# The second batch's projections made in the opening, attention sums saved partly by ScalarE, and later loads of the fourth group

**Trace summary.** How to read it: one execution, slowest core, us unless ns; L and a number is a source line. 1 busy time by engine, 2 the same in 40 slices (tenths; PEclk the granted TensorE clock), 3 DMA queues, 4 the chain that set the end, 5 groups by cost and what they waited for, 6 DMA issues and landing times.

```text
span 774.9 us, 19725 instructions
## 1 busy us (share of the span) xinstructions
PE 733.5 (95%) x7245; PEld 207.7 (27%) x7245; DVE 661.6 (85%) x733; ACT 621.9 (80%) x1199; POOL 219.5 (28%) x344
## 2 busy tenths in 40 slices
PE   8499999999999999999999999999999999999996
PEld 4012222222232223222232222323232222222324
DVE  6678989899899998899899898989899998999314
ACT  4016988898888898899988898898988888889872
POOL 3300130614122350364123260364013310332212
PEclk9669999999999999999999999999999999999999
DMA  3626000034445000134436000134336000110010
GB/s 129 140 44 153 7 9 7 23 79 89 88 81 141 8 6 8 37 77 91 89 76 141 12 7 8 34 76 95 75 67 132 19 9 7 36 31 5 4 28 14
DMA packets 40832, 42.30 MB, mean 55 GB/s; under 512 B 17488, under 2 KB 27600, under 8 KB 40736
## 3 DMA queue, kind: packets, MB, share of 16 engines
q1 hardware_dynamic: 40736, 41.05, 24.3%
HBM read 21.00 MB, written 18.19 MB: 51 GB/s over the span
## 4 chain that ended last, share of the span: by engine, by line
PE 75%; DVE 11%; issue 5%; ACT 4%; DMA 4%; SPq 1%; POOL 0%; POOLq 0%; DVEq 0%; ACTq 0%
PE pv_bank L536 29%; PE score_bank L499 27%; PE score_bank L545 13%; DVE neg_max L967 8%; ACT probs L816 3%; PE row_bank L518 3%; DMA stacked_max<-max_row 1%; PE pv_bank L632 1%; DMA recips_kept<-head_sums 1%; DMA q_op<-stacked_max 1%; DVE stats L848 0%; PE pv_bank L721 0%; PE score_bank L656 0%; PE score_bank L587 0%; DVE rest L892 0%
## 5 line engine op out<-in xcount | busy, mean ns | idle before, releaser
L967 DVE TENSOR_REDUCE neg_max<-row_bank 128x1 f32<-128x1024 f32 x512 | 601.6, 1216 | 66.8 <-PE row_bank L518 62.3
L816 ACT ACTIVATE probs<-score_bank 128x512 f32<-128x512 f32 x1024 | 550.4, 597 | 81.0 <-issue 59.4
L518 PE MATMUL row_bank<-k_op,q_op 51*128 51x512 bf16 x1024 | 317.4, 391 | 16.8 <-DMA k_op<-stacked_kb 8.3
L499 PE MATMUL score_bank<-q_op,k_op 54*128 54x512 bf16 x1024 | 311.2, 382 | 13.3 <-ACT probs L816 8.7
L536 PE MATMUL pv_bank<-probs,v_cur 128*32 128x256 f32 (+1 forms) x2840 | 292.9, 484 | 1.4
L499 PEld LDWEIGHTS score_bank<-q_op,k_op 54*128 54x128 bf16 x1024 | 67.5, 93 | 296.6 <-ACT probs L816 261.0
L536 PEld LDWEIGHTS pv_bank<-probs,v_cur 128*32 128x32 f32 x2840 | 56.3, 107 | 137.9 <-issue 92.1
L518 PEld LDWEIGHTS row_bank<-k_op,q_op 51*128 51x128 bf16 x1024 | 64.0, 94 | 44.3 <-DVE neg_max L967 32.5
L1045 POOL CAST max_parts<-neg_max 128x16 bf16<-128x16 f32 x32 | 6.3, 196 | 210.4 <-DVE neg_max L967 210.4
L1086 POOL TENSOR_TENSOR pre_ln<-y_raw,x_b 128x128 f32<-128x128 f32 x28 | 12.8, 458 | 150.9 <-ACT y_raw L799 150.7
L773 ACT ACTIVATE max_row<-pv_bank 128x128 bf16<-128x128 f32 x32 | 9.0, 283 | 31.8 <-PE pv_bank L601 31.4
(11 more groups left out here) (128 smaller groups left out, 379.7 us busy)
## 6 DMA issues: line engine op xcount, KB each, us to landing
k_op<-stacked_k SPq DMA_DIRECT2D x32, 192.0 KB
q_op<-stacked_q SPq DMA_DIRECT2D x30, 192.0 KB
stacked_q<-q_parts SPq DMA_DIRECT2D x15, 192.0 KB, 2.3
stacked_k<-k_parts SPq DMA_DIRECT2D x15, 192.0 KB, 3.0
xT<-x_t SPq DMA_DIRECT2D x4, 512.0 KB, 5.0
resid_in<-x SPq DMA_DIRECT2D x8, 256.0 KB, 3.1
stacked_q<-q_parts SPq DMA_DIRECT2D x15, 128.0 KB, 2.7
stacked_k<-k_parts SPq DMA_DIRECT2D x15, 128.0 KB, 3.1
```

The costliest lines, as they stand in the source:

```text
L499: nc.tensor.matmul(bank[:], k_op[rows, 2 * g + pair, c * P:(c + 1) * P], q_op[rows, 2 * g + pair, qh * HALF:(qh + 1) * HALF], start=True, ...
L518: mm = nc.tensor.matmul(half_of(bank, kh), q_op[r:r + KB, 2 * g + pair, q0:q0 + P], half_of(k_op[r:r + KB, 2 * g + pair], kh), start=True, ...
L816: nc.scalar.activation(probs[:, c % PROBS_RING, hh, :], bank[:], ACT.Exp).then_inc(S["score_read"], 1)
L967: nc.vector.tensor_reduce(neg_max[:, unit % 2, hh, t:t + 1], bank[:], AX_X, ALU.max, negate=True).then_inc(S["row_read"], 1)
```

**Timings so far.**

- time, three runs: 777.52, 779.09, 781.0; median 779.09 us
- profiled execution: 776.69 us, span 774.9 us, mean granted clock 0.98
- TensorE matmul busy: 733.5 us (95%)
- VectorE busy: 661.6 us (85%)
- ScalarE busy: 621.9 us (80%)
- GpSimd busy: 219.5 us (28%)
- granted clock in slices of 19.4 us: 9669999..., 1.0 is 2.4 GHz
- chain that ended last: TensorE 75%, VectorE 11%, issue 5%, ScalarE 4%, DMA 4%

**Reference program.**

```python
# x: (4, 1024, 128), 16 heads of 8; per batch
q = split(x @ Wq.T + bq);  k = split(x @ Wk.T + bk);  v = split(x @ Wv.T + bv)
q_stp = q @ Wqs.T + bqs
cross_kv = jnp.cross(k @ Wks.T + bks, v @ Wvs.T + bvs, axis=-1)
scores = (einsum('bhqd,bhkd->bhqk', q, k) + einsum('bhqc,bhkc->bhqk', q_stp, cross_kv)) * temp
out = einsum('bhqk,bhkd->bhqd', softmax(scores, -1), v)
x = layernorm(x + out @ Wo.T + bo)
x = layernorm(x + relu(x @ W1 + b1) @ W2 + b2)
```

**Change tried.** The opening is cut in two segments: the projections and loads of the first batch, and `leading`, the ten steps of two maxima tiles each. `x_early` loads the second batch's x as soon as the first batch's projections have read `xT`. The jobs `q`, `ac`, `bd_staged` and `k` of the second batch go from the first batch's steps into `leading` (`PROJECT_AHEAD`), `kbias` and `v` to steps 0, 1 and 2 of the first batch, where twelve products of zeros stood. Twenty products of zeros follow the opening's `v`; two or four stand in each of the first eight leading steps; the three and the ten behind the maxima go. For ten of the units ScalarE copies `pv_bank` into `attn`, where VectorE did. The load of the fourth group in the next batch goes from step 4 to step 12. The hunks that give the segments names and pass them along are cut.

```diff
--- before.py
+++ after.py
@@ -26,7 +26,7 @@
 KS = KB + 3
 
 
-FIRST_WARMING, WHILE_SPLIT, WARMING, KEEPING_WARM, WHILE_NORM = 8, 3, 10, 4, 8
+FIRST_WARMING, WHILE_LOADED, KEEPING_WARM, WHILE_NORM = 8, 20, 4, 8
 C3 = 3 * H
 CR = 64 + C3
 VW = 32
@@ -66,6 +66,7 @@
     "store_part": {"stored0": 16 * 3},
     "load_part": {"loaded0": 16 * 2},
     "load_late": {},
+    "x_early": {"x": 16},
     "store_kb": {"kb_stored": 32},
     "stage_v": {"staged": 1},
     "max_split": {"max_split": 1, "pool_step": 3},
@@ -122,6 +123,7 @@
 PROBS_RING = 4
 MAX_ROWS_AT = 11
 MAX_AT = 16
+SAVED_BY_ACT = {"first": (0, 1, 2, 3), "middle": (-1,), "last": (-1, 0, 3, 4)}
 PE_JOBS = ("q", "ac", "bd_staged", "k", "kbias", "v", "wo_staged", "x1T", "ffn1", "ffn2_staged", "norm_most")
@@ -184,17 +186,17 @@
            (3, 10): [("k", 0)], (4, 0): [("k", 1)], (4, 4): [("k", 2)], (4, 8): [("k", 3)], (4, 10): [("split", 1)],
            (4, 12): [("kbias", 0)], (4, 13): [("split", 2)], (4, 15): [("store", 0), ("store_kb", 0)],
            (5, 0): [("v", 0)], (5, 8): [("v", 1)], (5, 12): [("store", 1)], (6, 12): [("store", 2)], (7, 12): [("store", 3)]}
-PROJECT_ALONE = {(0, 0): [("x_load", 0)], (1, 0): [("q", 0)], (1, 4): [("q", 1)], (1, 8): [("ac", 0)], (1, 9): [("split", 0)],
-                 (1, 12): [("ac", 1)], (2, 0): [("bd_staged", 0)], (2, 4): [("bd_staged", 1)], (2, 8): [("k", 0)], (2, 12): [("k", 1)],
-                 (3, 0): [("k", 2)], (3, 4): [("k", 3)], (3, 8): [("kbias", 0)], (3, 9): [("split", 1)], (3, 13): [("split", 2)],
-                 (4, 0): [("v", 0)], (4, 4): [("v", 1)], (4, 15): [("store", 0), ("store_kb", 0)], (5, 12): [("store", 1)],
-                 (6, 12): [("store", 2)], (7, 12): [("store", 3)]}
+PROJECT_AHEAD = {2: [("q", 0)], 3: [("q", 1)], 4: [("ac", 0)], 5: [("ac", 1)], 6: [("bd_staged", 0)], 7: [("bd_staged", 1)],
+                 8: [("max_split", 0), ("k", 0), ("max_rows", 0)], 9: [("k", 1), ("k", 2), ("k", 3)]}
+PROJECT_ALONE = {(0, 0): [("kbias", 0)], (0, 1): [("v", 0)], (0, 2): [("v", 1)], (1, 9): [("split", 0)],
+                 (2, 9): [("split", 1)], (3, 9): [("split", 2)], (4, 15): [("store", 0), ("store_kb", 0)],
+                 (5, 12): [("store", 1)], (6, 12): [("store", 2)], (7, 12): [("store", 3)]}
 PROJECT_FIRST = [("q", 0), ("ac", 0), ("split_first", (0, 0)), ("prepare", 0), ("bd", 0), ("ac", 1), ("bd", 1), ("k", 0),
                  ("k", 1), ("k", 2), ("k", 3), ("kbias", 0), ("split_first", (1, 0)), ("split_first", (1, 1)),
                  ("split_first", (2, 0)), ("prepare_late", 0), ("q", 1), ("split_late", 0), ("store_part", (0, 0)),
                  ("load_part", (0, 0)), ("store_part", (1, 0)), ("store_part", (1, 1)), ("store_kb", 0), ("load_part", (1, None)),
-                 ("load_kb", 0), ("store_part", (0, 1)), ("store", 1), ("load_late", 0), ("load", 1), ("load_kb", 1),
-                 ("v", 0), ("v", 1), ("stage_v", 0), ("stage_v", 1), ("stage_v", 2), ("stage_v", 3)]
+                 ("load_kb", 0), ("x_early", 1), ("store_part", (0, 1)), ("store", 1), ("load_late", 0), ("load", 1), ("load_kb", 1),
+                 ("v", 0), ("v", 1), ("warm", WHILE_LOADED), ("stage_v", 0), ("stage_v", 1), ("stage_v", 2), ("stage_v", 3)]
 
 
 class Step:
@@ -237,13 +239,11 @@
                 jobs.append(("max_split", u + 1))
             if s == MAX_ROWS_AT and chained:
                 jobs.append(("max_rows", u + 1))
-            if not tail_before and u == 0 and s < 3:
-                jobs.append(("warm", KEEPING_WARM))
             if not tail_before and u == 0 and 3 <= s < TILES:
                 jobs.append(("warm_beside", KEEPING_WARM // 2))
             if tail_before and (u, s) == (0, 2):
                 jobs.append(("stage_v", -1))
-            if tail_before and (u, s) == (0, 4):
+            if tail_before and (u, s) == (0, 12):
                 jobs += [("load", -1), ("load_kb", -1)]
             if s == 1 and u % GROUPS and (u < GROUPS or project_next):
                 jobs.append(("gather", divmod(u - 1, GROUPS)))
@@ -277,11 +277,17 @@
 
 
 def opening_steps():
-    steps = [Step(jobs=[("weights", 0), ("x_load", 0)] + PROJECT_FIRST)]
+    return [Step(jobs=[("weights", 0), ("x_load", 0)] + PROJECT_FIRST)]
+
+
+def leading_steps():
+
+    steps = []
     for step in range(OPENING_STEPS):
-        chain = [("max_split", 0), ("warm", WHILE_SPLIT), ("max_rows", 0)] if step == TILES else []
-        steps.append(Step(maxima=max_tiles(2 * step, 2 * step + 2), jobs=chain))
-    steps[-1].jobs.append(("warm_on", WARMING))
+        jobs = list(PROJECT_AHEAD.get(step, []))
+        if step < TILES:
+            jobs.append(("warm", KEEPING_WARM // 2 if jobs else KEEPING_WARM))
+        steps.append(Step(maxima=max_tiles(2 * step, 2 * step + 2), jobs=jobs))
     for g in (2, 3):
         steps[-1].jobs += [("store", g), ("load", g), ("load_kb", g)]
     return steps
...
@@ -327,34 +333,22 @@
 
 
 def build(nc, x, x_t, w, out):
-    opening = Segment(opening_steps())
-    first = Segment(batch_steps(True, False))
-    middle = Segment(batch_steps(True, True))
-    last = Segment(batch_steps(False, True))
-    closing = Segment(closing_steps())
+    opening, leading = Segment("opening", opening_steps()), Segment("leading", leading_steps())
+    first, middle = Segment("first", batch_steps(True, False)), Segment("middle", batch_steps(True, True))
+    last, closing = Segment("last", batch_steps(False, True)), Segment("closing", closing_steps())
     loops = BATCH - 2
-
-    def start_of(segment, i=0):
-
-        before = {opening: [], first: [opening], middle: [opening, first], last: [opening, first] + [middle] * loops,
-                  closing: [opening, first] + [middle] * loops + [last]}[segment]
-        base = {n: sum(s.total[n] for s in before) for n in NAMES}
-        if segment is middle:
-            base = {n: i * middle.total[n] + base[n] if middle.total[n] else base[n] for n in NAMES}
-        segment.base = base
+    order = [opening, leading, first] + [middle] * loops + [last, closing]
+
+    def start_of(segment, n):
+
+        segment.base = {name: sum(s.total[name] for s in order[:n]) for name in NAMES}
         segment.opening, segment.closing = segment is opening, segment is closing
-        segment.batch = {opening: -1, first: 0, middle: i + 1, last: BATCH - 1, closing: BATCH}[segment]
+        segment.batch = max(n - 2, 0)
 
     def program(eng, emit):
 
-        for segment in (opening, first):
-            start_of(segment)
-            emit(segment)
-        for i in range(loops):
-            start_of(middle, i)
-            emit(middle)
-        for segment in (last, closing):
-            start_of(segment)
+        for n, segment in enumerate(order):
+            start_of(segment, n)
             emit(segment)
 
     def wait(eng, sem, count):
@@ -599,7 +593,7 @@
                         wait(pe, S["max_split"], seg.after("max_split", ("max_split", i)))
                         for hh in range(GH):
                             mm = nc.tensor.matmul(pv_bank[VW * hh:VW * (hh + 1), 0:P], max_parts[:, hh, :], ident_b[:],
-                                                  start=seg.opening, stop=True, skip_group_check=True)
+                                                  start=seg is leading, stop=True, skip_group_check=True)
                         mm.then_inc(S["max_turned"], 1)
                     elif kind == "last_values":
                         wait(pe, S["score_read"], seg.base["score"])
@@ -815,6 +809,10 @@
                             alone(act)
                             nc.scalar.activation(probs[:, c % PROBS_RING, hh, :], bank[:],
                                                  ACT.Exp).then_inc(S["score_read"], 1)
+                    if step.finished is not None and step.finished in SAVED_BY_ACT[seg.name]:
+                        wait(act, S["pv_done"], seg.after("pv", step.pv))
+                        qh, g = divmod(step.finished % UNITS, GROUPS)
+                        nc.scalar.activation(attn[:, qh, g, :], pv_bank[:], ACT.Identity).then_inc(S["attn_saved"], 1)
                     for kind, i in step.jobs:
                         job(kind, i)
@@ -966,7 +964,7 @@
                         alone(dve)
                         nc.vector.tensor_reduce(neg_max[:, unit % 2, hh, t:t + 1], bank[:], AX_X, ALU.max,
                                                 negate=True).then_inc(S["row_read"], 1)
-                    if step.finished is not None:
+                    if step.finished is not None and step.finished not in SAVED_BY_ACT[seg.name]:
                         wait(dve, S["pv_done"], seg.after("pv", step.pv))
                         alone(dve)
                         qh, g = divmod(step.finished % UNITS, GROUPS)
@@ -1146,6 +1144,12 @@
                         alone(sp)
                         sp.dma_start(xT[:].unsqueeze(1), x_t[bass.ds(seg.batch + 1, 1)].rearrange("b d t -> d b t"))\
```

(12 more changed lines are left out.)

**Outcome.** New time over old: 0.9839, so faster.

The changed kernel takes 766.44 us (764.33 to 766.86), the kernel before on the same chip 778.37 us (777.52 to 781.0). The ratio is 0.9839, 95% interval 0.9811 to 0.9867: 12 us faster. The profiled executions differ by 10.5 us of span (774.9 to 764.4).

The account below looks back on a forecast made before the run. The slowest engine was taken to set the step period, VectorE's maxima where no job stands. Savings of 8 (jobs), 3 (copies) and 1.5 (later load) less 1 (early load) took 11.5 off 779.1: predicted 768 us, 760 to 776.

Parts of the forecast that it names:

- the one named: First batch: twelve jobs leaving or moving to its start save 7.6 us, with kbias and TensorE's waits 8 us.
- The price of a job: First batch, pair of steps: a job of 1.01 us on TensorE costs only 0.63 us of time.
- the 2.45 us: Two steps without a job, 148.59 to 151.04 us: TensorE has slack and VectorE's two maxima set this pace.
- VectorE would set the pace: Steps without a job: VectorE's two maxima are slowest and TensorE has slack; period 2.45 us against 3.08 with one.
- The opening: Before the first batch: moved jobs are free there, with 1 us of loss allowed for the early load of x.
- I expect 2.4 GHz here: Opening: zeros during loads shorten the idle stretch; two maxima, two zeros and a job take about 2.3 us.
- the strongest counter-case named: Opening: clock stays 1.2 GHz, jobs and zeros cost twice, some 15 us, time about 783 us; slower had chance 0.04.
- the jobs have to be free: Opening: VectorE sets the pace, 4.88 us busy of 5, so the moved jobs should add no time.
- ScalarE's ten copies of attn: Saving attn: ten copies of 0.68 us leave VectorE, some 0.3 us of each stays, so 3 us saved.
- the later load: One batch: the reciprocals' store, 5.11 us beside that load and 2.56 elsewhere, is left alone; 1.5 us saved.
- The sum: Whole kernel: 11.5 us off 779.1, about 767.6 us.

**Why the prediction was right, and what in it was off.**

The forecast was 768 us in a range of 760 to 776; the kernel takes 766.44 us, down from 778.37. The main cause is the one named: the projection jobs of the second batch left four units of the first batch, in which TensorE had set the pace. Those units went from 85.71 to 75.15 us. With the jobs alone put back they took 85.32 us, and the kernel took 772.24 us; with the jobs alone moved it took 770.74 us, 7.1 us under the kernel before. In what follows, a turning is the place where TensorE turns a unit's maxima; there is one for each unit, so the turnings divide the time alike in every kernel.

1. The price of a job was read as 0.63 us, from one pair of steps with a job (3.08 us) and one without (2.45 us); with twelve jobs and the kbias product that gave 8 us. It was 10.6 us in the trace, and 10.2 with the jobs put back. The mis-sized term is this one, and the step that failed is the choice of the 2.45 us as the pace of VectorE's two maxima: in that pair TensorE waited 0.25 us for an exponential of ScalarE, and VectorE made a copy of attn of 0.68 us beside its maxima. A pair in units with no jobs takes 18.60 / 8 = 2.33 us, and there the chain runs through VectorE's maxima. 3.08 - 2.33 is 0.75 us, thirteen times that 9.8; the 0.4 to 0.8 us that are left were not traced.

2. That VectorE would set the pace once the jobs were gone was right: from 80 to 150 us it rose from 62.44 to 68.49 us busy, its waits for TensorE's raw scores fell from 7.5 to 1.0 us, and the chain went over to it.

3. The opening was priced at 1 us and lost 3.3. The step that failed is "I expect 2.4 GHz here". The twenty products of zeros, of which the trace has 19, lasted 4.26 us, TensorE then idled 3.78 us, and from 26 to 35 us the granted clock was 0.50, that is 1.2 GHz. Four zeros took 1.9 us there, and TensorE became the slowest engine (8.30 us busy of 9, VectorE 5.55). With 38 zeros in place of 20 the idle time was 0.56 us, the clock stayed at 2.4 GHz, and the loss against the kernel before was 0. The clock alone does not explain it: with the jobs put back and the same clock of 0.50, the first turning came at 50.17 us and not at 52.10. So it took both, the low clock and the jobs. From 36 to 45 us, with the clock back, VectorE was busy 8.85 us of 9 with the jobs put back and made up for the slow stretch; in the changed kernel, with the jobs there, it was busy 7.73 of 9. That the jobs have to be free was not quite met even at 2.4 GHz: the second turning came at 76.11 us with them and at 74.96 with them put back. From the first turning to the second 1.55 us more were lost, with a store of the maxima that took 3.57 us in place of 1.46; with 38 zeros it took 1.46 again, and why it differs was not settled.

   A clock of 1.2 GHz through the whole opening, at a price of 15 us, was the strongest counter-case named, and it came true in part: the clock was back at 2.4 GHz from about 36 us on, and 3.3 us were lost. Without zeros in these steps, in the kernel before, TensorE was busy 4.29 us of 5 from 30 to 35 us and the clock was still 0.50 at 50 us; in the changed kernel it was busy all 5 of them, and from 36 to 40 us the clock was 0.98.

   The Trainium skill (TensorE: Matmul & The Clock Gate, "Wait — 56ns, not 53.3ns?") gives 426.7 ns from the start of one matmul of 512 columns to the start of the next, back to back, on the cold array (1.2 GHz) and 215.7 ns on the warm one (2.4 GHz); the zeros here agree roughly: four spanned 1.89 us at 1.2 GHz and 19 spanned 4.26 us at 2.4 GHz, 0.47 and 0.22 us each with the end of the last in it.

4. ScalarE's ten copies of attn were priced at 3 us and the later load at 1.5, together 4.5. Added to the kernel that has only the jobs moved, they brought 4.8 us (770.74 to 765.92 us); taken back one at a time, each cost 1.4 to 1.5 us of span. Neither is the split that was written. In the first batch the four copies brought at most 0.4 us, and with them alone back on VectorE nothing (75.13 against 75.15 us). At the start of the second and the third batch one copy brought 0.3 us each, which the second batch did not keep. Of the 5.0 us between the traces of those two kernels, 3.1 are one wait at the start of the last batch, where the reciprocals' store, the fourth group's loads and the store of the maxima share one queue. The kernel before did not have this wait (42.18 us for those two units, 45.36 with the jobs alone moved, 42.23 with all parts), so it is no part of what the two parts save against the kernel before. Against that kernel, the third batch, the last batch and the end are 3.3 us shorter (1.57, 1.48 and 0.24), and how that divides between the two parts is not shown: the last batch alone differs by 1.2 us between traces in which nothing of it was edited. So the 4.5 us stood near the one figure and 1.2 us over the other, and its split is not shown.

5. The sum: 8 + 3 + 1.5 - 1 = 11.5 was forecast. In the traces it was 10.6 + 3.3 - 3.3 = 10.6 us (their spans differ by 10.5 us), and the median times differ by 12. The jobs brought 2.6 us more than forecast, the other two parts 1.2 us less, and the opening lost 2.3 us more. These errors cancelled, so only the total was forecast well, and that was in part luck.

**What to carry to other kernels.**

Take the price of a job against the pace of the next slowest engine, read in a stretch that has no jobs at all, and not against a neighbouring step. A stretch that one engine paces for tens of microseconds gives back most of a job, here about 0.8 of its 1.01 us, even where three engines look 90% busy. When work is moved into a stretch that is idle, make sure that TensorE is kept busy right up to it: filler that ended 3.8 us too early did not hold the clock, TensorE fell behind at the half clock, and the moved work then left it no room to catch up. And when parts of a change are put together one by one, compare each stretch with the kernel before as well: a part can repair what another has just broken.

**What the runs showed of the hardware.**

The store of the turned maxima (32 KB) took very different times in the same place of the program, from its issue to the issue of the load that waits for it: 1.46 us before, with the jobs put back, and with 38 zeros, and 2.95 to 3.57 us in the five other traces. The chain of the changed kernel in the opening (start us, us, what):

```profile
52.75 3.56 DMA stacked_max<-max_row
...
56.60 1.40 DMA q_op<-stacked_max
```

In every trace in which the store was slow, one transfer of the instruction queue (0.02 MB) lies between 50.5 and 57 us; in the three in which it was fast, none does. That goes together in all eight traces, but nothing was changed to try it, so it stays open whether the one holds up the other.

The clock also fell once in the middle of the kernel: with the moved jobs alone, TensorE was busy 6.71 us of 10 at the start of the last batch, with one idle stretch of 2.90 us, and in the next 5 us the granted clock was 0.66. With the fourth group's loads alone put back it was busy 7.71 of 10, with 1.89 us idle at most, and in the changed kernel taken again 8.18 of 10; in both the clock stayed at 1.00. This is one trace, and nothing was changed to try it.
